# Gathered edge tiles in a ring of 48, read by the visits at addresses from a table, in a three-layer graph attention kernel

## The diff under test

Each of the 1,616 tiles of a layer is gathered once, in the order of the edges, into a ring of 48 tiles; before, each of the 1,712 tiles of the visits was gathered. A visit finds its two tiles at an address that a table holds, and VectorE loads eight such addresses into registers per step, once for the logits and once for the weighing. A row in the ring stays as it is: the weighted rows go to a buffer of their own. As the addresses of two visits may lie anywhere in the ring, the logits' addition and the weighing are done visit by visit, in eight instructions each, instead of one and two. The lots of four gathered tiles are counted by GpSimd in order of arrival, and GpSimd frees a lot by a second table. The indices of the tiles come by DMA. The slots of the other tables, and the steps in one body of the loop, go from four to two on VectorE, ScalarE and TensorE.

```diff
-SLOTS = 4
-
-
+SLOTS = 2
...
+TILES = GROUPS * BT
+LOT = 4
+RING = 48
+LOTS_RING = RING // LOT
+SET = 16
+SETS = TILES // SET
+LOTS_SET = SET // LOT
+LOTS_ALL = TILES // LOT
+IDX = 2 * RING // SET
...
+                link(dve.tensor_copy(T.free_at[0:1, :], path[0:1, :].rearrange("p (c j) -> p c j", j=LOT // BT)
+                                     [:, :, LOT // BT - 1]))
...
+                link(dve.tensor_copy(visit_i3[:, 0, :], win_of[:, :]))
+                link(dve.tensor_scalar(ring_of[:, :], group_of[:, :], float(RECIP), None, ALU.mult))
+                link(dve.tensor_copy(visit_i3[:, 1, :], ring_of[:, :]))
+                link(dve.tensor_scalar(visit_i3[:, 1, :], visit_i3[:, 1, :], RECIP_BITS, None, ALU.arith_shift_right))
+                link(dve.tensor_copy(ring_of[:, :], visit_i3[:, 1, :]))
+                link(dve.scalar_tensor_tensor(ring_of[:, :], ring_of[:, :], -float(RING // BT), group_of[:, :],
+                                              ALU.mult, ALU.add))
+                link(dve.tensor_scalar(ring_of[:, :], ring_of[:, :], float(BT), None, ALU.mult))
+                link(dve.tensor_copy(visit_i3[:, 1, :], ring_of[:, :]))
+                link(dve.tensor_scalar(visit_i3[:, 2, :], group_idx[:, :], 1, None, ALU.arith_shift_right), "win")
...
+    def ring_tiles(n):
+
+        return nc.values_load_multi_w_load_instructions(T.win[32:33, bass.ds(n * GV, GV)], (DVE,), min_val=0,
+                                                        max_val=RING - BT)[1]
+
+    def lot_landed(c, u):
+
+        return 64 * (slot_total(LOTS_ALL, c % LOTS_RING, LOTS_RING) * l + u + 1)
...
-            def step(n, u):
-                need(pool, S.idx_ready, N0 + n + 1)
-                for t in range(GT):
-                    if t % 4 == 0:
-                        need(pool, S.summed, GV * (N0 + n - GS) + (t + 4) // BT)
+            def landed_lot(i, u, k):
+
+                c = LOTS_SET * u + k
+                round_ = IDX * LOTS_SET // LOTS_RING * uses(i, u, IDX) + c // LOTS_RING
+                need(pool, S.gathered[c % LOTS_RING], lot_landed(c, round_))
+                pool.sem_inc(S.arrived, 1)
+
+            def step(i, u):
+                need(pool, S.idx_in[u], 16 * (slot_total(SETS, u, IDX) * l + uses(i, u, IDX) + 1))
+                free = None
+                if not isinstance(i, int) or i * SET >= RING:
+                    free = nc.values_load_multi_w_load_instructions(
+                        T.free_at[0:1, bass.ds(i * LOTS_SET - LOTS_RING, LOTS_SET)], (POOL,), min_val=0,
+                        max_val=NB - 1)[1]
+                for k in range(LOTS_SET):
+                    if free is not None:
+                        need(pool, S.weighed, GV * N0 + free[k] + 1)
                         pool.sem_inc(T.passed, 1)
-                    pool.indirect_dma_start(
-                        S.rows[:, u, t, :], None, T.rows_d[l],
-                        bass.IndirectOffsetOnAxis(ap=S.idx[:, u, t:t + 1].bitcast(U32), axis=0),
-                    ).then_inc(S.gathered[u], 16)
-            steps(pool, NG, GS, step)
+                    for j in range(LOT):
+                        at = (LOTS_SET * u + k) % LOTS_RING * LOT + j
+                        pool.indirect_dma_start(
+                            S.rows[:, at, :], None, T.rows_d[l],
+                            bass.IndirectOffsetOnAxis(ap=S.idx[:, u, k * LOT + j:k * LOT + j + 1].bitcast(U32), axis=0),
+                        ).then_inc(S.gathered[at // LOT], 16)
+                    if k > 0:
+                        landed_lot(i, u, k - 1)
+                    elif not isinstance(i, int) or i > 0:
+                        landed_lot(i - 1, u - 1, LOTS_SET - 1)
+            steps(pool, SETS, IDX, step)
+            landed_lot(SETS - 1, (SETS - 1) % IDX, LOTS_SET - 1)
...
+            def indices(i, u):
+
+                if not isinstance(i, int) or i >= IDX:
+                    need(sp, S.arrived, LOTS_ALL * l + LOTS_SET * (i - IDX + 1))
+                sp.dma_start(S.idx[:, u, :], src_t[:, bass.ds(i * SET, SET)]).then_inc(S.idx_in[u], 16)
+
             def step(n, u):
+                tables(n, u % GS)
+                if l < 2:
+                    blank(n)
+                if not isinstance(n, int) or IDX <= n + 1 < SETS:
+                    indices(n + 1, (u + 1) % IDX)
+
+            def tables(n, u):
...
+            for i in range(IDX):
+                indices(i, i)
+            steps(sp, NG, IDX, step, tail=NG - SETS + 1)
...
-                need(dve, S.gathered[u], 16 * GT * landed(n, u))
-                el = S.rows[:, u, :, :].rearrange("p t (h k) -> p t h k", k=HD + 1)[:, :, :, HD]
-                dve.tensor_tensor(S.pre[:, :].rearrange("p (t h) -> p t h", h=HEADS), el,
-                                  S.fwd.rearrange("p (t h) -> p t h", h=HEADS), ALU.add).then_inc(S.pre_ready, 1)
-                need(dve, S.pre_ready, N0 + n + 1)
+                at = ring_tiles(n)
+                last = dve.value_load(T.win[64:65, bass.ds(n * GV + GV - 1, 1)], min_val=0, max_val=LOTS_ALL - 1)
+                need(dve, S.arrived, LOTS_ALL * l + last + 1)
+                for v in range(GV):
+                    el = S.ring[:, bass.ds(at[v] * ROW, BT * ROW)].rearrange("p (t h k) -> p t h k", t=BT, k=HD + 1)
+                    one = slice(v * BT * HEADS, (v + 1) * BT * HEADS)
+                    dve.tensor_tensor(S.pre[:, one].rearrange("p (t h) -> p t h", h=HEADS), el[:, :, :, HD],
+                                      S.fwd[:, one].rearrange("p (t h) -> p t h", h=HEADS), ALU.add
+                                      ).then_inc(S.pre_ready, 1)
+                need(dve, S.pre_ready, GV * (N0 + n + 1))
...
-            def weigh(n, u, half):
+            def weigh(n, u, half, at):
                 need(dve, S.ex_ready, N0 + n + 1)
-                m = GT // 2 * HEADS
-                r = S.rows[:, u, half * GT // 2:(half + 1) * GT // 2, :].rearrange("p t (h k) -> p (t h) k", k=HD + 1)
-                w = S.ex[:, half * m:(half + 1) * m].unsqueeze(2).to_broadcast([P, m, HD])
-                dve.tensor_tensor(r[:, :, 0:HD], r[:, :, 0:HD], w, ALU.mult).then_inc(S.weighted, 1)
+                for v in range(half * GV // 2, (half + 1) * GV // 2):
+                    m = BT * HEADS
+                    raw = S.ring[:, bass.ds(at[v] * ROW, BT * ROW)].rearrange("p (m k) -> p m k", k=HD + 1)
+                    out = S.weighted[:, u, v * BT:(v + 1) * BT, :].rearrange("p t (h k) -> p (t h) k", k=HD + 1)
+                    dve.tensor_tensor(out[:, :, 0:HD], raw[:, :, 0:HD],
+                                      S.ex[:, v * m:(v + 1) * m].unsqueeze(2).to_broadcast([P, m, HD]), ALU.mult
+                                      ).then_inc(S.weighed, 1)
...
+                at = ring_tiles(n + 1) if has(1) else None
...
-                    weigh(n + 1, nxt, 0)
+                    weigh(n + 1, nxt, 0, at)
...
-                need(act, S.weighted, 2 * (N0 + n))
+                need(act, S.weighed, GV * (N0 + n))
+                need(act, S.summed, GV * (N0 + n - 1))
                 below = S.below[:, :].rearrange("p (h t) -> p h t", t=GT)
                 nc.scalar.activation(S.ex.rearrange("p (t h) -> p h t", h=HEADS), below, ACT.Exp
                                      ).then_inc(S.ex_ready, 1)
-                w = S.rows[:, u, :, :].rearrange("p t (h k) -> p h t k", k=HD + 1)[:, :, :, HD]
+                w = S.weighted[:, u, :, :].rearrange("p t (h k) -> p h t k", k=HD + 1)[:, :, :, HD]
...
-                need(pe, S.weighted, 2 * (N0 + n) + v // (GV // 2) + 1)
+                need(pe, S.weighed, GV * (N0 + n) + v + 1)
...
-                    i = nc.tensor.matmul(S.sum_ps[v % SUMS][:, 0:ROW], S.hot[:, u % 2, t, :], S.rows[:, u, t, :],
+                    i = nc.tensor.matmul(S.sum_ps[v % SUMS][:, 0:ROW], S.hot[:, u, t, :], S.weighted[:, u, t, :],
...
-        self.idx = sb("idx", [P, SLOTS, GT], I32)
-        self.rows = sb("g_rows", [P, SLOTS, GT, ROW])
+        self.idx = sb("idx", [P, IDX, SET], I32)
+        self.rows = sb("g_rows", [P, RING, ROW])
+        self.ring = self.rows[:, :, :].rearrange("p t r -> p (t r)")
+        self.weighted = sb("weighted", [P, SLOTS, GT, ROW])
...
-        T.win = sb("win", [1, VP], I32)
+        T.win = sb("win", [65, VP], I32)
+        T.free_at = sb("free_at", [1, LOTS_ALL], I32)
```

More of the change, by code:

```diff
@@ L33 @@
 CH = -(-NB // P)
+TILES = GROUPS * BT
[7 more added lines that the diff above has]
+IDX = 2 * RING // SET
+RECIP_BITS = 16
+RECIP = -(-(1 << RECIP_BITS) // (RING // BT))
+assert all(g * RECIP >> RECIP_BITS == g // (RING // BT) for g in range(GROUPS))
+assert SETS * SET == TILES and RING % SET == 0
 VP = CH * P
@@ L150, in edge_tables @@
         edge = sb("edge", [1, 1 + BT * (P + 1)])
-        banks = [ctx.enter_context(nc.psum_tensor(f"tp{i}", [P, 512], F32)) for i in range(8)]
+        banks = [ctx.enter_context(nc.psum_tensor(f"tp{i}", [P, 512], F32)) for i in range(4)]
```

(109 more changed lines are left out.)

53 lines of the change are left out of this document (19 added, 34 removed).

## The program it belongs to

```
h = (x @ W).reshape(N_NODES, HEADS, HEAD_DIM)          # 8 heads of 32
el = einsum('nhd,hd->nh', h, al);  er = einsum('nhd,hd->nh', h, ar)
e = leaky_relu(el[src] + er[dst], 0.2)
m = segment_max(e, dst)
ex = exp(e - m[dst])
s = segment_sum(ex, dst)
out = segment_sum(h[src] * (ex / s[dst])[:, :, None], dst) + b
```

## Baseline

| | |
|---|---|
| time, median of 3 | 7,941.84 us (7,941.72 to 7,942.7) |
| the profiled execution | 7,936.73 us, span 7,935.1 us |
| TensorE matmul busy | 5,491.6 us (69%) |
| VectorE busy | 4,984.4 us (63%) |
| ScalarE busy | 3,088.5 us (39%) |
| GpSimd busy | 5,211.9 us (66%) |
| granted TensorE clock, mean | 0.711 of full speed |
| DMA | 1,066 MB, mean 134 GB/s |

### One profiled run, no edit

One profiled execution on the slowest core, in us unless ns is written; L12 is line 12 of the kernel. 1 busy time (PEld: TensorE's weight loads), 2 busy tenths in 40 slices (PEclk: granted clock), 3 DMA queues, 4 the chain that ended last, 5 costly groups with the idle time before them and its releaser, 6 DMA issues. The chain is left out here.

```text
span 7935.1 us, 130202 instructions
## 1 busy us (share of the span) xinstructions
PE 5491.6 (69%) x21430; PEld 3821.0 (48%) x21431; DVE 4984.4 (63%) x10864; ACT 3088.5 (39%) x8603; POOL 5211.9 (66%) x5484
## 2 busy tenths in 40 slices
PE   4947777777777576766666667666667676767856
PEld 2535454445544454444444445444444444444555
DVE  5756666666666566666666666566666666665434
ACT  2434444444444344444443434434344444442122
POOL 1167777777777477777777775577777777773243
PEclk8966766776777767667676767776667767666578
DMA  2145555555555355555555553444444444443225
GB/s 68 67 133 151 150 149 148 149 150 150 150 149 144 111 150 148 150 148 149 146 148 143 148 142 102 126 135 138 136 137 137 132 134 132 134 132 108 75 94 180
DMA packets 545717, 1066.09 MB, mean 134 GB/s; under 512 B 157880, under 2 KB 328869, under 8 KB 545254
## 3 DMA queue, kind: packets, MB, share of 16 engines
q0 software_dynamic: 261984, 737.08, 35.6%
q1 hardware_dynamic: 277034, 319.60, 12.4%
q10 hardware_dynamic: 6364, 6.40, 0.2%
HBM read 943.32 MB, written 119.17 MB: 134 GB/s over the span
## 5 line engine op out<-in xcount | busy, mean ns | idle before, releaser
L641 POOL DMA_INDIRECT g_rows<-rows_d,idx x5136 | 4904.8, 955 | 1651.6 <-issue 1534.8
L935 PE MATMUL sum_ps<-g_rows,hot 128*128 128x264 f32 x10272 | 3912.5, 537 | 20.6 <-DVE acc L777 10.4
L935 PEld LDWEIGHTS sum_ps<-g_rows,hot 128*128 128x128 f32 x10272 | 2573.4, 268 | 698.0 <-issue 160.1
L777 DVE TENSOR_TENSOR acc<-acc,sum_ps 128x264 f32 x2568 | 1092.0, 425 | 962.3 <-PE sum_ps L935 828.8
L838 ACT ACTIVATE square<-row,neg_loc 128x128 f32<-128x128 f32 x5136 | 1644.6, 391 | 100.9 <-ACT hot L841 5.6
L853 ACT ACTIVATE ex_ps<-below_m 128x128 f32<-128x128 f32 x321 | 90.4, 282 | 3658.2 <-DVE below_m L753 3658.2
L761 DVE TENSOR_TENSOR g_rows<-g_rows,ex_ps 128x2048 f32<-128x2048 f32 x642 | 1463.9, 2281 | 0.0
L899 PE MATMUL turn_ps<-ident,e 128*128 128x128 f32 x321 | 136.7, 426 | 1532.6 <-DVE e L696 1532.6
L841 ACT ACTIVATE hot<-square,one 128x512 f32<-128x512 f32 x1284 | 926.8, 722 | 148.2
L899 PEld LDWEIGHTS turn_ps<-ident,e 128*128 128x128 f32 x321 | 55.7, 174 | 1656.8 <-issue 1262.8
L702 DVE TENSOR_TENSOR_SCAN er_ps<-flags,turn_ps 128x128 f32<-128x128 f32 x321 | 137.6, 429 | 969.3 <-issue 967.5
(11 more groups left out here) (259 smaller groups left out, 5223.8 us busy)
## 6 DMA issues: line engine op xcount, KB each, us to landing
loc_row<-loc_d SPq DMA_DIRECT2D x321, 512.0 KB
g_rows<-rows_d,idx POOLq DMA_INDIRECT x5136
slots_d<-blank SPq DMA_DIRECT2D x214, 258.0 KB
flags<-flag_d SPq DMA_DIRECT2D x2568, 8.1 KB
x_slots<-slots_d SPq DMA_DIRECT2D x56, 258.0 KB, 2.8
rows_d<-g_rows SPq DMA_DIRECT2D x14, 924.0 KB, 4.2
c_y<-homes_d SPq DMA_DIRECT2D x14, 896.0 KB, 10.3
chains<-chain_d SPq DMA_DIRECT2D x642, 0.5 KB
```

The source lines that it names most:

```text
L641: pool.indirect_dma_start(S.rows[:, u, t, :], None, T.rows_d[l], bass.IndirectOffsetOnAxis(ap=S.idx[:, u, t:t + 1].bitcast(U32), axis=0),) ...
L777: dve.tensor_tensor(w, w, S.sum_ps[v % SUMS][:, 0:ROW], ALU.add).then_inc(S.added, 1)
L935: i = nc.tensor.matmul(S.sum_ps[v % SUMS][:, 0:ROW], S.hot[:, u % 2, t, :], S.rows[:, u, t, :], start=(j == 0), stop=(j == BT - 1))
```

## Measured

Change in run time: +36.2%.

The kernel after takes 10,814.96 us (10,809.69 to 10,819.03) where the one before takes 7,941.78 us: 1.362 times as long (95% interval 1.360 to 1.364), +2,873 us.

The account below looks back on a forecast made before the run. GpSimd's gathers and VectorE's in-order chain through TensorE were taken as nearly equal bounds, the change lengthening the latter. Terms summed to +6.0 us a step, 321 steps, +1,930 us: 9,870 us, range 9,150 to 10,450.

Parts of the forecast that it names:

- the gathers saved bring nothing: GpSimd in the edge pass: 288 gathers removed, 360 us, which alone bring nothing while VectorE needs its 20 us a step.
- the price of a batch of loads: VectorE, before the maxima and the logits: 2.0 us a batch of eight addresses, 4.0 us for two, 0.3 for one word.
- the turns of the loop: VectorE, once per loop body: wait of 5.63 instead of 2.50 us, twice as often with two-step bodies, +0.8 us a step.
- the small pieces: VectorE: logits' addition as eight small ones, +0.9 us a step; two weighings as eight of 512 elements, +0.8.
- TensorE running ahead: Finer weighing and the pauses let TensorE run ahead of some additions, whose waits are 2.6 us a step: -0.8 us.
- The strongest way to the other side: Register loads run ahead behind queued instructions, small pieces cost little, shorter gather list sets the end: about 7,600 us; faster 0.1.

## Review

### Why the prediction was right in its direction and wrong in its size

The prediction said: 9,870 us, 9,150 to 10,450; the 288 gathers saved bring nothing, because VectorE's in-order chain is as long as GpSimd's list and the change lengthens it by 6.0 us a step. Measured: 10,815 us, +8.95 us a step over 321 steps.

- **Main cause.** The instructions that check each loaded register against its bounds, two for each word, stand in order on VectorE's and TensorE's queues. The change raises the batches of eight words from one to three per step on VectorE. With the checks behind the batches left out and everything else kept, the kernel with the ring took 7,897 us instead of 10,815; with those on VectorE alone left out, 8,445 us. The kernel before without them took 7,819 us, so that with no checks in either the ring costs 78 us and not 2,873. A check costs about 0.14 us: without sixteen of them the pause ahead of the logits fell from 4.14 to 1.93 us. By this price the 34 checks that the change adds are 4.7 of the 8.95 us a step, and the loads that they follow another 1.9 (an estimate from the records). Some 340 us of the 2,918 gained are long turns of the loop, at which VectorE stood still behind the branch; they went with the checks.
- **Right: the gathers saved bring nothing, VectorE sets the step.** GpSimd, which before idled nearly only on its own queue, waits 3,321 us for VectorE's weighing. The same loads put into the kernel before, without the ring, cost 2,055 us. With the checks of its own batches away, the kernel before took 7,819 us and its VectorE waited 1,011 us for gathered rows, which is where GpSimd's list binds.
- **Wrong: the price of a batch of loads, the step that failed.** The prediction took 2.0 us for a batch of eight words, from a pause of 2.50 us less a part for the transpose in it, and 4.3 us in all for two batches and one word. The records of that step show that the batch filled the whole pause and more: its load started at 3,024.24, with the instruction ahead of the pause, and its last check ended just before the scan at 3,027.11, 2.9 us in all. The transpose ran beside it, so subtracting it was the error. A batch measures 0.6 us for the load and sixteen checks of 0.14 us. The one word was put at 0.3 us and measures 0.9, as its load is nearly as long as that of eight words. Two batches and a word are then 6.6 us a step against the 4.3 forecast; put into the kernel before alone they cost 2,055 / 321 = 6.4. Using a batch again in every second step measured 2.9 us each in steps that have no long turn. The two pauses grew by (2,206.6 - 969.3) / 321 = 3.9 and (1,398.2 - 129.9) / 321 = 4.0 us a step, 7.8 us, against 5.1 forecast with the turns of the loop.
- **Right in size, in part by luck: the turns of the loop,** +0.8 us a step forecast for a body of two steps instead of four. By the mean steps of the layers, the long turns cost 340 us in the kernel after and 105 us before ((20.74 + 20.73 - 2 x 20.24) x 106), a difference of 0.7 us a step. But it isn't the number of turns alone: they are long in two of three layers, and in none once the body is 17 instructions shorter, when the packets of the instruction queue fall from 571 to 70. The prediction had counted every turn as long. The Trainium skill, "Runtime: NRT & Kernel Launch", section "Instruction fetch mechanics", says that a taken branch whose target lies outside a window of two pages of 256 instructions has to fetch it before execution goes on. The trace agrees: VectorE stands still for 3.1 us behind the branch in the two layers in which the instruction queue moves 266 and 267 packets, and for 0.23 us in the layer in which it moves 16. No run here varied the body's place alone.
- **Somewhat too dear: the small pieces,** 1.7 us a step forecast, 0.80 + 0.38 = 1.2 in busy time. Alone, in the kernel before, they took 294 us, of which 68 are long turns.
- **Wrong: TensorE running ahead,** -0.8 us a step forecast. VectorE's idle time ahead of the additions went from 962 to 990 us. TensorE works in order too, with transposes between its sums that need what VectorE makes: it idled 3,143 us ahead of the transpose of the logits (1,533 before) and 1,683 us for the scan's result (439 before), so VectorE's pauses stop both.
- **The strongest way to the other side,** loads that run ahead behind queued work and 7,600 us, did not come: a batch started only when the instruction before it had started, which hid some 0.4 us of 2.9, and without checks 7,897 us was reached, not 7,600.

The terms, with what they measured: pauses with turns 7.8 (5.1 forecast), pieces 1.2 (1.7), TensorE +0.1 (-0.8): 9.1 us against the 8.95 measured. Of the 7.8, the loads with their checks are 6.6 and the turns 0.7; the last 0.5 is not itemised.

What stays open: what the ring's remaining 78 us against the kernel before without checks consist of (loads, pieces, or addresses held in registers), how the 548 us of TensorE's checks divide between the checks' own time and the clock, and where in the program the loop's body must lie for a turn to be short.

### What to carry to other kernels

An address from a table is not only a load: look in the program order at what the compiler puts behind it, and price the whole batch by the pause that an existing batch makes, counted from the start of the instruction before it (2.9 us here), not after taking off what runs beside it. On an engine that works in order and is on the chain that sets the end, load each table once per step, and where the table's construction bounds its values, leave out the run-time checks. That was worth 2,918 us in the kernel with the ring and 120 us in the kernel before, where another engine's list was just as long. Before cutting an engine's list, take away a microsecond or two from the one beside it in a trial. If the time falls little and a wait for the first engine appears, as here (1,011 us for gathered rows), the cut may be worth making; whether it would have been here, no run tested apart from the ring.

### What the runs showed of the hardware

- A bounds check of a loaded word is two instructions, 0.28 us a pair on VectorE's and on TensorE's queue, 0.14 us each (sixteen on VectorE: a pause of 4.14 us became 1.93 us). TensorE's sixteen a step, 2.2 us of its queue, cost 548 us over 321 steps, 1.7 us a step.
- Loading one word from a table into a register took 0.53 us and loading eight at once 0.6 to 0.8 us. With no wait between them, the load started 0.01 us after the instruction before it (4,006.62 and 4,006.61).
- A turn of the loop stopped VectorE for 3.1 us in two layers and for 0.23 us in the other layer of the same program, and for 0.22 to 0.23 us in all layers when the body was 17 instructions shorter.
- The mean granted clock of TensorE was lower in the kernels with the longer pauses: 0.657 in the kernel after, 0.711 before, 0.750 in the ring without checks. In the last of these, four products of 128 x 264 took 2.12 us right after a pause of 8 us, and 1.16 us some 5 us later. The granted clock was 0.50 and 1.00 in these two stretches, the lower and the higher of the two levels, 1.2 and 2.4 GHz:

```profile
4030.22 0.45 PE L961 MATMUL turn_ps<-ident,e 128*128 128x128 f32 x1 [8.07 <-DVE e L764]
4030.64 2.12 PE L997 MATMUL sum_ps<-weighted,hot 128*128 128x264 f32 x4
...
4035.28 1.16 PE L997 MATMUL sum_ps<-weighted,hot 128*128 128x264 f32 x4
```
